# The start of the expert stage: woven into the last turns of self-attention, or issued behind them

### Which function is being tuned?

```python
# self-attention: 16 heads of 8, rotary, per sequence of 32 tokens
qkv = x @ Wqkv + bqkv
q = q * cos + rotate_half(q) * sin
k = k * cos + rotate_half(k) * sin
probs = softmax(einsum('bhtd,bhsd->bhts', q, k) / sqrt(D), -1)
out = einsum('bhts,bhsd->bhtd', probs, v) @ Wout + bout
# expert stage
xn = rms_norm(x, gamma_x)
se = rms_norm(slot_embeds, gamma_slot)
logits = einsum('bsd,etd->bset', xn, se)
dispatch = softmax(logits, axis=1)
slots = einsum('bsd,bset->betd', xn, dispatch)
h = gelu(slots @ w1, approximate=False)
processed = h @ w2
combine = softmax(logits.reshape(b, s, e * t), -1)
out = einsum('bnd,bsn->bsd', processed, combine)
```

### Which lines change?

The expert stage's turns -4, -3 and -2 are taken out of self-attention's turns 14, 15 and 16 and issued behind them, on each of the four engines. GpSimd's part for groups 0 to 2 becomes the first three passes of its loop. The waits that stood ahead of single steps of the early groups are put ahead of the whole stage on TensorE, and TensorE now waits for the last write of self-attention before its first expert instruction. The start of every other stage and the use of the PSUM banks are unchanged.

```diff
@@ self_pe, self_act, self_dve: the turn of self-attention
-                if isinstance(g, int) and g >= G - 2:
-                    moe_pe(pe, g - G - 2)
...
-                if isinstance(g, int) and g >= G - 2:
-                    moe_act(act, g - G - 2)
...
                 if isinstance(g, int) and g == 0:
                     weight_scales(dve)
-                if isinstance(g, int) and g >= G - 2:
-                    moe_dve(dve, g - G - 2)
                 if near(-1):
                     dve.wait_ge(s["s_out_mm"], g)
...
@@ self_pool
                 if near(-1):
                     add_bias(pool, 1, g - 1, r_s["bo"])
-                if isinstance(g, int) and g >= G - 2:
-                    moe_norm(pool, g - G + 2)
                 if near(1):
                     self_blocks(pool, g + 1)
@@ moe_pe
             def norm_T(g):
-                if g == 0:
-                    pe.wait_ge(s["seT_sb"], 1)
-                    pe.wait_ge(s["s_kr"], G)
                 at_least(pe, "m_dsub", g)
...
             def logits(g):
-                if g > 3:
-                    pe.wait_ge(s["x_upd"], 2 * G + g - 3)
-                elif g == 0:
-                    pe.wait_ge(s["ln_xnT"], TURNS[1] + G)
+                at_least(pe, "x_upd", 2 * G + g - 3)
...
                 if k == 0:
-                    if g == 0:
-                        pe.wait_ge(s["x_upd"], 2 * G)
-                        pe.wait_ge(s["f_wmean"], 2)
                     pe.wait_ge(s["m_dT"], g + 1)
...
-            moe_turns(body, turn)
-
-        def moe_turns(body, turn):
-            for g in range(-1, G + 1) if turn is None else (turn,):
+            pe.wait_ge(s["x_upd"], 2 * G)
+            pe.wait_ge(s["seT_sb"], 1)
+            pe.wait_ge(s["f_wmean"], 2)
+            moe_turns(body)
+
+        def moe_turns(body):
+            for g in range(-4, G + 1):
                 body(g, lambda k: 0 <= g + k < G)
@@ moe_dve, norms(g)
-                if g == 0:
-                    dve.wait_ge(s["ln_ps"], TURNS[1] + G)
@@ moe_norm is now norms inside moe_pool
         def moe_pool(pool):
...
-            with pool.Fori(3, G) as g:
-                moe_norm(pool, g)
+            with pool.Fori(0, G) as g:
+                norms(g)
```

More of the change, by code:

```diff
@@ L1053, in weight_scales, with moe_pe @@
             dve.tensor_scalar(w_fac[:], w_m[:], 1.0 / 127.0, None, ALU.mult).then_inc(s["f_wmean"], 1)
-        def moe_pe(pe, turn=None):
+        def moe_pe(pe):
             def norm_T(g):
-                if g == 0:
-                    pe.wait_ge(s["seT_sb"], 1)
-                    pe.wait_ge(s["s_kr"], G)
                 at_least(pe, "m_dsub", g)
@@ L1184, in body, with moe_act @@
                     norm_T(g + 3)
-            moe_turns(body, turn)
-        def moe_turns(body, turn):
-            for g in range(-1, G + 1) if turn is None else (turn,):
+            pe.wait_ge(s["x_upd"], 2 * G)
[4 more added lines that the diff above has]
+            for g in range(-4, G + 1):
                 body(g, lambda k: 0 <= g + k < G)
-        def moe_act(act, turn=None):
+        def moe_act(act):
             def norm_T(g):
@@ L1250, in body, with moe_dve @@
                     xattn_act(act, 1, "kv1")
-            moe_turns(body, turn)
-        def moe_dve(dve, turn=None):
+            moe_turns(body)
+        def moe_dve(dve):
             def norms(g):
@@ L1389, in ternary, with norms @@
                     dve.tensor_scalar(wq[i][:], w_tmp[:], -1.0, None, ALU.max).then_inc(s["f_wq3"], 1)
[L1391 to L1398, removed]
-        def moe_pool(pool):
-            with pool.Fori(3, G) as g:
-                moe_norm(pool, g)
+            moe_turns(body)
+        def moe_pool(pool):
+            def norms(g):
+                ln_pow(pool, 2, g)
+                wait_apart(pool, (s["m_ss"], g + 1))
+                pool.tensor_scalar(m_cl[:], m_ss[:], 1e-24, None, ALU.max).then_inc(s["m_clip"], 1)
+                pool.wait_ge(s["m_clip"], g + 1)
+                pool.tensor_tensor(m_rn[:], m_cl[:], pow_half[:], ALU.pow).then_inc(s["m_rn"], 1)
+            with pool.Fori(0, G) as g:
+                norms(g)
         c_lr = sb("c_lr_sb", [32, 2, P])
```

### What did one profiled run look like?

How to read it: one execution, slowest core, us unless ns; L and a number is a source line. 1 busy time by engine, 2 the same in 40 slices (tenths; PEclk the granted TensorE clock), 3 DMA queues, 4 the chain that set the end, 5 groups by cost and what they waited for, 6 DMA issues and landing times. The chain is left out here.

```text
span 1001.1 us, 27644 instructions
## 1 busy us (share of the span) xinstructions
PE 876.3 (88%) x8072; PEld 576.6 (58%) x8074; DVE 706.9 (71%) x1999; ACT 721.3 (72%) x2021; POOL 367.0 (37%) x756
## 2 busy tenths in 40 slices
PE   6999999998688857899999999999999999793443
PEld 4777777776577732344444444777777777451121
DVE  3787787887688835655555543778777877687886
ACT  4888888887355514888998896888888888433555
POOL 3454464454677531001101002446545544431110
PEclk9999999999999967999999999999999999755555
DMA  6111111110000000000000000111111110000000
GB/s 211 39 37 31 42 31 37 37 37 28 1 1 0 1 1 1 1 2 1 1 2 1 1 2 11 36 39 31 37 37 37 37 31 23 2 0 1 1 21 21
DMA packets 23523, 22.71 MB, mean 23 GB/s; under 512 B 2224, under 2 KB 22960, under 8 KB 23344
## 3 DMA queue, kind: packets, MB, share of 16 engines
q1 hardware_dynamic: 23472, 22.06, 7.3%
HBM read 21.00 MB, written 1.05 MB: 22 GB/s over the span
## 5 line engine op out<-in xcount | busy, mean ns | idle before, releaser
L447 ACT ACTIVATE probs<-scores_ps,neg_max 128x257 f32<-128x257 f32 x512 | 236.0, 474 | 27.8 <-DVE neg_max L526 27.5
L526 DVE TENSOR_REDUCE neg_max<-scores_ps 128x1 f32<-128x257 f32 x512 | 184.1, 417 | 43.2 <-PE scores_ps L287 43.2
L295 PE MATMUL bank<-cols_first,probs 128*128 128x128 f32 x1024 | 147.4, 276 | 1.3 <-DVE x_all L560 1.3
L224 POOL TENSOR_SCALAR veps<-mv 128x1 f32<-128x1 f32 x96 | 21.3, 222 | 317.4 <-DVE mv L218 317.2
L1222 ACT ACTIVATE probs<-scores_ps 128x512 f32<-128x512 f32 x205 | 111.4, 616 | 22.8 <-PE scores_ps L1115 18.3
L295 PEld LDWEIGHTS bank<-cols_first,probs 128*128 128x128 f32 x1024 | 115.5, 141 | 19.4 <-issue 16.3
L287 PE MATMUL scores_ps<-kT,q_bd 32*128 32x257 f32 x1024 | 110.7, 429 | 2.0 <-ACT probs L447 0.2
L447 ACT ACTIVATION_READ_ACCUMULATOR probs<-scores_ps,neg_max 128x1 f32 x512 | 104.2, 204 | 0.0
L669 POOL TENSOR_TENSOR oH<-oT 128x256 f32<-128x256 f32 x32 | 23.3, 727 | 191.1 <-DVE oT L553 191.1
L545 DVE COPY v_key<-bank 128x256 f32<-128x256 f32 x128 | 54.3, 424 | 46.9 <-PE bank L274 29.5
L1115 PE MATMUL scores_ps<-xw,disp 32*128 32x512 f32 x410 | 85.2, 655 | 0.0
(11 more groups left out here) (209 smaller groups left out, 1973.0 us busy)
## 6 DMA issues: line engine op xcount, KB each, us to landing
ctxT<-in_ctx_main SPq DMA_DIRECT2D x128, 128.0 KB, 2.0
cols_last<-in_cols_last SPq DMA_DIRECT2D x1, 1057.5 KB, 10.0
x_all<-in_x SPq DMA_DIRECT2D x1, 960.0 KB, 7.2
cols_moe<-in_cols_moe SPq DMA_DIRECT2D x1, 769.0 KB, 7.7
cols_self<-in_cols_self SPq DMA_DIRECT2D x1, 646.0 KB, 8.2
out_x<-x_all SPq DMA_DIRECT2D x1, 512.0 KB, 3.0
out_x<-x_all SPq DMA_DIRECT2D x1, 384.0 KB, 2.6
cols_first<-in_cols_first SPq DMA_DIRECT2D x1, 371.5 KB, 2.9
```

The source lines that it names most:

```text
L295: mm = pe.transpose(PTB[k][:, (c % 2 * KB + kb) * P:(c % 2 * KB + kb + 1) * P], probs[:, b, c, kb * P:(kb + 1) * P], ident[:])
L447: nc.scalar.activation(probs[:, b, c, :], bank[c][:, 0:KM + 1], ACT.Exp, bias=neg_max[:, b, c:c + 1], scale=1.0, accum_out=row_sum[:, b, c ...
L526: dve.tensor_reduce(neg_max[:, b, c:c + 1], bank[c][:, 0:KM + 1], AX.X, ALU.max, negate=True).then_inc(s["mx_sb"], 1)
```

### How long did it take before?

| | |
|---|---|
| median of three runs | 1002.18 us (1000.67 to 1007.3) |
| the profiled execution | 1002.88 us, its span 1001.1 us |
| busy share of the span | PE 88%, DVE 71%, ACT 72%, POOL 37% |
| last write of self-attention (L920) starts | 374.43 us |
| first hidden product (L1115) starts | 388.39 us |

### Faster or slower?

New time over old: 0.9963, so close to no change.

| | before | after |
|---|---|---|
| median | 1003.58 us (1000.02 to 1007.3, 22 runs) | 998.97 us (995.85 to 1003.98, 22 runs) |
| ratio after to before | | 0.9963, 95% interval 0.9952 to 0.9974 |
| span of the profiled execution | 1001.1 us | 998.5 us |

The kernel became faster by 0.37%. On 1003.58 us the interval is 2.6 to 4.8 us.

A forecast was written before the change was run, and what follows sets the result against it. No engine was the limit, but a chain across all of them up to the first hidden product. 12 us won less 8 to 9 given back, less up to 1 for GpSimd's loop, likeliest 2 off: 1000.3 us, between 996 and 1005.

The forecast's parts named there:

- The masks start once the previous scores are done, and the last scores about 5.6 us sooner.: Self-attention's last group: GpSimd's head masks start near 347.1 us, not 354.13; last scores near 351.6, some 5.6 us earlier.
- The last write comes about 12 us sooner.: End of self-attention: last write near 361.9 us at full clock, or near 364 if TensorE's clock falls; 12 us won.
- the ordinary turn: Self-attention turn before the change: 8.8 us from scores' start (339.97) to that group's output projection (348.74), used for the estimate.
- The bare start-up gives 8 to 9 us back, as the maximum of the first logits stands behind GpSimd's work on two rows and a part of the third.: Expert start-up behind the last write: about 8 us of GpSimd rows, maximum at 370 to 372.5 us, 8 to 9 given back.
- GpSimd's loop costs up to 1 us.: Expert stage on GpSimd: the loop's first passes are now on the chain, taking up to 1 us off the gain.
- The 14.6 us from that maximum to the first hidden product stay.: Expert start-up: the 14.6 us from the first logits' maximum to the first hidden product stay unchanged.
- The sum.: Whole kernel: 12 us won, 8 to 9 given back, gain 1 to 4, less up to 1 for the loop; likeliest 2.
- The low clock could eat the whole gain.: Self-attention's tail and bare start-up: low clock stretches both, little comes back, about 1012 us; slower by over 1% 0.05.

### Why was the prediction right?

**The main cause.** Before the change GpSimd, which carries its work out in order, held the expert stage's norms of row 0 ahead of the head masks of self-attention's last group. It stood 5.66 us waiting for that row and started the masks 8.7 us behind the bias of group 14; after the change they start 1.7 us behind it. With nothing but these two pieces of GpSimd's work swapped in the kernel before, the time was 993.56 us against 1003.47 (ratio 0.9895, interval 0.9877 to 0.9914), more than the 0.37% that the timed change brought. With the masks held back by 4 us in the kernel after, it was 1005.33 us (ratio to before 1.0020), and the gain was gone. With nothing but self-attention's write put ahead of the expert turn's work on VectorE in the kernel before, it was 1004.57 us (ratio 1.0013). The stall is therefore what the change took away, and the change paid for that with the overlap of the expert start-up. The order of issue on TensorE and ScalarE was not changed alone in any run.

**The in-order queue.** In the kernel before GpSimd did no work for 5.66 us although the masks that it was to make next were already wanted: they could start 1.7 us behind the bias. The page "PSUM — Partial Sum Buffer" of the Trainium skill, section "Engine vs sequencer instructions", says that the queues of ScalarE, VectorE and GpSimd are strict FIFO; these runs agree, with the masks' start moving from 8.7 to 1.7 us behind the bias when the order of issue alone was changed.

**Point by point.**

- *The masks start once the previous scores are done, and the last scores about 5.6 us sooner.* Measured: 5.8 us sooner, counted from the bias row.
- *The last write comes about 12 us sooner.* Measured: 12.4, and 16.6 us from the bias to the write where 16.5 were foreseen. That the number fits so well is in part luck, as two misses cancel. The 16.5 stood for full clock, but the last value products took 1.39 us where 1.08 is usual, and the output projection 2.08 and not 1.13, 1.26 us more together. And the last group, with no other group's work between its steps, otherwise went through faster than the ordinary turn that the estimate was taken from: from the start of its scores to the start of its projection took 8.45 us and not 8.77, with the slower value products in it. About 2.5 of the 12.4 us were no gain at the first hidden product: in the kernel before the last write stood behind the expert work on VectorE, and with that order alone changed it came 2.5 us sooner and the first hidden product did not.
- *The bare start-up gives 8 to 9 us back, as the maximum of the first logits stands behind GpSimd's work on two rows and a part of the third.* The size came out: from the last write to that maximum took 8.35 us, and before, the maximum had started 0.60 us ahead of the last write, together 8.95 us. The path did not. VectorE did put its part of the third row ahead of the maximum, but the step that follows it (371.77 us) was released by TensorE's transposes of the logits, which ended at 371.73, behind the maximum's end at 371.60. The chain went through row 0 alone, then through TensorE's logits at 1.2 GHz (2.04 us), the copy of them, and these transposes (1.12 us). That both ways come out so close is luck.
- *GpSimd's loop costs up to 1 us.* Its rows follow each other in 2.71 and 2.80 us, where a row of the unrolled code took 2.59 (351.54 to 354.13), and its first row begins 0.47 us behind VectorE's statistics, where it had been 0.17. Of these about 0.6 us only the 0.3 ahead of the first row are on the chain, for the same reason.
- *The 14.6 us from that maximum to the first hidden product stay.* This step missed: they took 15.15. From 379 to 386 us the granted clock was 0.50 (1.2 GHz) after and 0.74 before, and the two sets of four transposes that start at 378.63 and 381.13 us took 1.12 us each and not 0.66. That is 0.92 us, and it is all there when the time is counted from the transposes of the first logits, which are on the chain: 15.46 us to the first hidden product, where it was 14.54.
- *The sum.* 12.43 less 8.95 less 0.59 is 2.89 us at the first hidden product; counted by the transposes of the first logits it is the same, 12.43 less 8.62 (they start 8.04 us behind the last write, and before had started 0.58 ahead of it) less 0.92. At the end of the traces it is 3.2, by the timed runs 2.6 to 4.8. Forecast were 1 to 4 us with 2 as likeliest. The likeliest was low by about 1 to 2 us.
- *The low clock could eat the whole gain.* It was there in the tail and in the start-up, but these longer products add up to about 2.2 us (1.26 and 0.92), far from the 12 us by which 1012 lies above the forecast of 1000.3.

**What the prediction did not see.** It gave the stall no price beyond the 5.6 us by which the scores come sooner. The stall is worth 8.1 us: with the two pieces on GpSimd swapped in the kernel before, the first hidden product came 8.07 us sooner. TensorE, which hadn't stood still, did the next products at a higher granted clock: the scores took 1.06 us and not 2.05, the value products 1.08 and not 1.87, the last group's transposes 0.62 and not 1.06. The weaving itself is worth 5.2 us: with the masks right in both, the first hidden product came 34.90 us behind the bias when woven and 40.08 when not. The change is the difference of those two, 8.1 won and 5.2 given up. These are figures of single traces; the timed ratios (0.9895 and 0.9963) make the stall 10.5 us, the change 3.7 and the weaving 6.8.

### What carries over to other kernels?

Before an overlap of two stages is undone or credited, look at each in-order engine for a piece of the new stage that waits ahead of a piece that the old stage still needs. Here one such place cost more than the overlap brought, so that taking the overlap away looked like a gain, and swapping two pieces on GpSimd gave about 10 us where the change gave about 4. Count milestones from a row that the change can't have touched, because the traces here reach the border up to 2.8 us apart.

### What did the runs show of the hardware?

TensorE's clock fell from full speed to 1.2 GHz although the engine had never stood still for long. In the kernel after TensorE was busy 4.38 of the 7 us from 351 to 358, its longest idle stretch there 1.1 us (355.95 to 357.05), and the products from 358.38 on already ran slower. The page "TensorE: Matmul & The Clock Gate" of the Trainium skill, section "Part 1: The HAM clock gate (the "warmup" mystery)", says that the default state is the throttled one and that activity releases it. The trace agrees as far as it goes: the granted clock was 0.50 through the thin start-up and came back to 1.00 by 393 us, behind the first dense products (TensorE busy for all 7 us from 386 to 393). So a stall cost twice here, once as the wait and once in the slower products behind it. When one wait on GpSimd in the kernel after started the masks 4.06 us later, the last scores came only 2.83 us later, but the first hidden product 4.56: the value products behind the scores took 1.75 us and not 1.08, and the output projection 2.08 and not 1.16.
